# Cross-attention in single fp32 matmuls, with the layer normalisation applied on ScalarE

### Which function is being tuned?

```python
xn = (x - mean(x)) / sqrt(var(x) + 1e-5)
Q, K, V = xn @ Wq + bq, ctx @ Wk + bk, ctx @ Wv + bv      # split in 16 heads of 16
attn = softmax(Q @ K.T / sqrt(16))                        # L2: masked first
x = x + (attn @ V) @ Wo + bo
```

### What was edited?

In the three attention layers the operands of queries, scores and projection stay in fp32 and each of these is one matmul instead of three; the low parts, their VectorE instructions, and the splitting of weights and keys go. The masked key blocks on GpSimd are one tile instead of two. The normalised x is written by ScalarE (scale 1/std, bias -mean/std) after the head exponentials of unit 1, not by VectorE; GpSimd computes the bias with two small multiplications. Unit 1 stays head by head. The bias row of the projection stays in fp32r.

```diff
@@ class Norm, pool_rstd @@
         g.tensor_tensor(self.rstd[:, p, :], self.ve[:, p, :], self.c.neg_half[:, :], ALU.pow).then_inc(self.rstd_done, 1)
+        if self.on_act:
+            g.wait_ge(self.rstd_done, upto(b, 1))
+            g.tensor_tensor(self.shift[:, p, :], self.mv[:, p, :, 0], self.rstd[:, p, :], ALU.mult).then_inc(self.shift_done, 1)
+            g.wait_ge(self.shift_done, upto(b, 2, 1))
+            g.tensor_tensor(self.shift[:, p, :], self.shift[:, p, :], self.c.minus_one[:, :], ALU.mult).then_inc(self.shift_done, 1)
+
+    def act_xn(self, a, b, p, free):
+        a.wait_ge(self.shift_done, upto(b, 2))
+        if second(b):
+            free(a)
+        for t in range(TB):
+            a.activation(self.xn[:, p, t, :], self.c.x[:, b * TB + t, :], ACT.Identity, scale=self.rstd[:, p, t:t + 1],
+                         bias=self.shift[:, p, t:t + 1]).then_inc(self.xn_done, 1)
...
@@ attention, TensorE: queries @@
-                        last = split3(pe, c.ps[:, F_BANK, m * S:(m + 1) * S], [w[:, k, m * P:(m + 1) * P] for w in wq_s],
-                                      [x[:, k, :] for x in xt], k == 0, k == KC - 1)
+                        last = pe.matmul(c.ps[:, F_BANK, m * S:(m + 1) * S], wq[:, k, m * P:(m + 1) * P], xt[:, k, :],
+                                         start=k == 0, stop=k == KC - 1)
@@ scores @@
-                for i, (a, b_) in enumerate(((0, 0), (0, 1), (1, 0))):
-                    for q, bank in enumerate(banks):
-                        rows = slice(q * P // 2, (q + 1) * P // 2)
-                        last = pe.matmul(c.ps[:, bank, 0:QUAD], qt[a][rows, p, m, t * P:(t + 1) * P],
-                                         k_diag[b_][rows, p, m, :, :], start=not masked and i == 0, stop=i == 2)
+                for q, bank in enumerate(banks):
+                    rows = slice(q * P // 2, (q + 1) * P // 2)
+                    last = pe.matmul(c.ps[:, bank, 0:QUAD], qt[rows, p, m, t * P:(t + 1) * P], k_diag[rows, p, m, :, :],
+                                     start=not masked, stop=True)
@@ project @@
-                        split3(pe, to, [x[:, m, t * P:(t + 1) * P] for x in ot], [w[:, m, :] for w in wo_s], m == 0, False)
+                        pe.matmul(to, ot[:, m, t * P:(t + 1) * P], wo[:, m, :], start=m == 0, stop=False)
...
@@ VectorE step (keys_low, x_low, q_low, o_low and the splits of the weights go with it) @@
-                if exists(e):
-                    o_low(e, 1)
...
-                if exists(g):
-                    norm.dve_xn(v, g, p, lambda v: v.wait_ge(norm.turned, upto(b, 1)))
...
-                if exists(g):
-                    x_low(g)
...
-                if exists(b):
-                    o_low(b, 0)
...
-                if exists(g):
-                    q_low(g, p)
...
@@ ScalarE step @@
                     exps(f, q, 1)
                     place_values(f, q)
+                if exists(g):
+                    norm.act_xn(a, g, p, lambda a: a.wait_ge(norm.turned, upto(b, 1)))
                 if exists(b):
                     keep(b, "unit2")
@@ GpSimd, diag @@
-                for to, part in zip(k_diag, kt):
-                    g_.tensor_tensor(to[:, p, :, :, :],
...
+                g_.tensor_tensor(k_diag[:, p, :, :, :],
```

More of the change, by code:

```diff
@@ L103, in __init__ @@
         self.neg_half = sb("neg_half", [P, 2], F32)
+        self.minus_one = sb("minus_one", [P, 2], F32)
         self.euler = sb("euler", [P, 16], F32)
@@ L806, with __init__ @@
 class Norm:
-    def __init__(self, core, name, ctx):
-        self.c = core
+    def __init__(self, core, name, ctx, on_act=False):
+        self.c, self.on_act = core, on_act
         sb, sem = (lambda n, s, d: core.sb(f"{name}_{n}", s, d, ctx)), (lambda n: core.sem(f"{name}_{n}", ctx))
@@ L822, in __init__ @@
         self.turned = sem("ln_turned")
+        if on_act:
+            self.shift = sb("ln_shift", [P, 2, TB], F32)
+            self.shift_done = sem("ln_shift_done")
     PER = 2 * TB + 1
@@ L898, in attention @@
         bias_col, bo_row = c.att_bias_col[name], sb("bo_row", [1, D])
-        norm = Norm(core, name, ctx)
-        wq_s = [sb("wq_hi", [P, KC, D], F32R), sb("wq_lo", [P, KC, D], F32R)]
-        wo_s = [sb("wo_hi", [P, KC, D], F32R), sb("wo_lo", [P, KC, D], F32R)]
+        norm = Norm(core, name, ctx, on_act=True)
         bo_rows = sb("bo_rows", [P, D], F32R)
-        kt = [sb("kt_hi", [P, KC, B * S2], F32R), sb("kt_lo", [P, KC, B * S2], F32R)]
-        k_diag = [sb("k_diag_hi", [P, 2, 2, HC // 2, S2], F32R), sb("k_diag_lo", [P, 2, 2, HC // 2, S2], F32R)]
+        kt = sb("kt", [P, KC, B * S2])
+        k_diag = sb("k_diag", [P, 2, 2, HC // 2, S2])
         v64 = sb("v64", [P, 2, 2, NP * 2 * DK])
         v13 = sb("v13", [HC * R13, 2, 2, P])
-        xt = [sb("xt_hi", [P, KC, S], F32R), sb("xt_lo", [P, KC, S], F32R)]
-        qt = [sb("qt_hi", [P, 2, KC, S], F32R), sb("qt_lo", [P, 2, KC, S], F32R)]
+        xt = sb("xt", [P, KC, S])
+        qt = sb("qt", [P, 2, KC, S])
         neg_max = sb("neg_max", [P, 2, U, HC])
@@ L917, in attention @@
         pt13 = sb("pt13", [HC * R13, 2, S])
-        ot = [sb("ot_hi", [P, KC, S], F32R), sb("ot_lo", [P, KC, S], F32R)]
+        ot = sb("ot", [P, KC, S])
         if masked:
@@ L922, in attention @@
         bias_ready, row_loaded = sem("bias_ready"), sem("row_loaded")
-        kt_banked, kt_hi_done, kt_done = sem("kt_banked"), sem("kt_hi_done"), sem("kt_done")
-        w_hi_done, w_split = sem("w_hi_done"), sem("w_split")
+        kt_banked, kt_done = sem("kt_banked"), sem("kt_done")
         v64_zero, rep_done, v_banked = sem("v64_zero"), sem("rep_done"), sem("v_banked")
         v64_done, v13_done = sem("v64_done"), sem("v13_done")
-        xt_hi_done, xt_done, q_banked = sem("xt_hi_done"), sem("xt_done"), sem("q_banked")
-        qt_hi_done, qt_done, ot_hi_done = sem("qt_hi_done"), sem("qt_done"), sem("ot_hi_done")
+        xt_done, q_banked = sem("xt_done"), sem("q_banked")
+        qt_done = sem("qt_done")
         k_diag_done = sem("k_diag_done")
@@ L977, in queries @@
                 pe.wait_ge(xt_done, upto(b, 1))
-                if isinstance(b, int) and b == 0:
-                    pe.wait_ge(w_split, 2)
                 for m in range(KC):
                     for k in range(KC):
-                        last = split3(pe, c.ps[:, F_BANK, m * S:(m + 1) * S], [w[:, k, m * P:(m + 1) * P] for w in wq_s],
-                                      [x[:, k, :] for x in xt], k == 0, k == KC - 1)
+                        last = pe.matmul(c.ps[:, F_BANK, m * S:(m + 1) * S], wq[:, k, m * P:(m + 1) * P], xt[:, k, :],
+                                         start=k == 0, stop=k == KC - 1)
                 last.then_inc(q_banked, 1)
@@ L989, in scores @@
                     pe.wait_ge(qt_done, upto(b, KC))
-                    pe.wait_ge(k_diag_done, upto(b, 2))
+                    pe.wait_ge(k_diag_done, upto(b, 1))
                 scores_read(pe, b, n - 2)
@@ L1121, in _ @@
             v.tensor_tensor(bo_rows[LO_ROW:LO_ROW + 1, :], bo_row[:, :], bo_rows[0:1, :].bitcast(F32), ALU.subtract).then_inc(bias_ready, 1)
[L1122 to L1157, removed]
             def max_shift(b, p, n):
@@ L1214, in step @@
                     sums(f, q, 1)
-                if exists(g):
-                    x_low(g)
                 if exists(f):
                     max_shift(f, q, 3)
-                if exists(b):
-                    o_low(b, 0)
-                if exists(f):
                     sums(f, q, 2)
-                if exists(g):
-                    q_low(g, p)
-            keys_low(0, KC)
             step(-LEAD, 0)
@@ L1229, in _ @@
                 v.memset(v64[:, i, :, :], 0.0).then_inc(v64_zero, 1)
-            keys_low(KC, NW)
             batches(v, step, LEAD - 1, TAIL)
@@ L1235, in _, with keys @@
             a.wait_ge(*c.loaded[name])
-            for raw_w, (hi, _) in ((wq, wq_s), (wo, wo_s)):
-                a.activation(hi[:, :, :], raw_w, ACT.Copy).then_inc(w_hi_done, 1)
-            def keys_high(w0, w1):
+            def keys(w0, w1):
                 for w in range(w0, w1):
@@ L1242, in keys_high @@
                     a.wait_ge(kt_banked, w + 1)
-                    a.activation(kt[0][:, m, n0:n0 + BW * S2], c.ps[:, 1 + w % 7, 0:BW * S2], ACT.Identity,
-                                 bias=bias_col[:, 1, m:m + 1]).then_inc(kt_hi_done, 1)
+                    a.activation(kt[:, m, n0:n0 + BW * S2], c.ps[:, 1 + w % 7, 0:BW * S2], ACT.Identity,
+                                 bias=bias_col[:, 1, m:m + 1]).then_inc(kt_done, 1)
             def exps(b, p, n):
@@ L1287, in keep_o @@
                     a.wait_ge(y_banked, upto(b - 1, 1))
-                a.activation(ot[0][:, m, :], c.ps[:, O_BANK, m * S:(m + 1) * S], ACT.Identity,
-                             bias=bias_col[:, 2, m:m + 1]).then_inc(ot_hi_done, 1)
+                a.activation(ot[:, m, :], c.ps[:, O_BANK, m * S:(m + 1) * S], ACT.Identity,
```

(23 more changed lines are left out.)

### Where does the old version spend its time?

How to read it: one execution, slowest core, us unless ns; L and a number is a source line. 1 busy time by engine, 2 the same in 40 slices (tenths; PEclk the granted TensorE clock), 3 DMA queues, 4 the chain that set the end, 5 groups by cost and what they waited for, 6 DMA issues and landing times. The chain is left out here.

```text
span 2425.1 us, 47184 instructions
## 1 busy us (share of the span) xinstructions
PE 1938.8 (80%) x14130; PEld 1662.8 (69%) x14130; DVE 1890.8 (78%) x4455; ACT 1107.9 (46%) x2985; POOL 1006.8 (42%) x1199
## 2 busy tenths in 40 slices
PE   3888466657888699999979998377777688887997
PEld 1767466655666499999966666267777566667997
DVE  2787799976999656565558887899999689986775
ACT  2343366664666433333336665122222266665554
POOL 0000122223666344444435555466666356652221
PEclk7998788897999899999989999589989899998998
DMA  5000000002000000000010000000000100000002
GB/s 165 1 0 0 18 1 0 0 1 66 1 0 0 18 1 1 0 0 0 1 37 1 0 0 1 17 1 0 0 0 0 35 1 0 0 1 1 0 0 70
DMA packets 27294, 26.63 MB, mean 11 GB/s; under 512 B 2545, under 2 KB 26437, under 8 KB 27205
## 3 DMA queue, kind: packets, MB, share of 16 engines
q1 hardware_dynamic: 27205, 25.54, 3.4%
HBM read 21.34 MB, written 4.19 MB: 11 GB/s over the span
## 5 line engine op out<-in xcount | busy, mean ns | idle before, releaser
L1365 POOL TENSOR_TENSOR L_prob<-L_raw,L_inv 128x512 f32<-128x512 f32 x192 | 204.8, 1067 | 290.2 <-DVE L_inv L1181 290.2
L1754 POOL TENSOR_TENSOR L1f_hid_lo<-L1f_hid,L1f_hid_hi 128x256 fp32r<-128x256 f32 x160 | 117.8, 741 | 221.2 <-ACT L1f_hid_hi L1715 221.2
L84 PE MATMUL ps<-L1f_xt_hi,L1f_w_hi 128*128 128x256 f32 x640 | 185.1, 289 | 0.3 <-DVE L1f_w_lo L1400 0.3
L1279 ACT ACTIVATE L_pt<-ps 128x512 f32<-128x512 f32 x192 | 114.7, 597 | 146.7 <-PE ps L1018 142.4
L84 PE MATMUL ps<-L1f_xt_hi,L1f_w_lo 128*128 128x256 f32 x640 | 180.9, 283 | 0.0
L84 PE MATMUL ps<-L1f_xt_lo,L1f_w_hi 128*128 128x256 f32 x640 | 180.9, 283 | 0.0
L1164 DVE TENSOR_REDUCE L_neg_max<-ps 128x8 f32<-128x616 f32 x192 | 152.5, 794 | 35.5 <-PE ps L1002 34.4
L1633 DVE TENSOR_TENSOR L1f_hid<-L1f_gate,ps 128x256 f32<-128x256 f32 x160 | 67.1, 420 | 140.6 <-ACT L1f_gate L1709 140.6
L1709 ACT ACTIVATE L1f_gate<-ps 128x256 f32<-128x256 f32 x160 | 61.5, 384 | 250.9 <-PE ps L84 250.9
L84 PE MATMUL ps<-L3f_xt_hi,L3f_w_hi 128*128 128x256 f32 x512 | 149.4, 292 | 5.5 <-DVE L3f_w_lo L1400 5.5
L1986 ACT ACTIVATE L3f_act<-ps,expert_b 128x256 f32<-128x256 f32 x256 | 107.3, 470 | 91.3 <-PE ps L84 91.3
(11 more groups left out here) (373 smaller groups left out, 7330.9 us busy)
## 6 DMA issues: line engine op xcount, KB each, us to landing
x_resid<-in_x SPq DMA_DIRECT2D x1, 4096.0 KB, 17.1
out_x<-x_resid SPq DMA_DIRECT2D x1, 4096.0 KB, 13.5
w_ffn<-in_w_t SPq DMA_DIRECT2D x2, 1024.0 KB, 8.8
w_ffn<-in_expert_w SPq DMA_DIRECT2D x2, 1024.0 KB, 7.2
ctx_t<-in_ctx_t SPq DMA_DIRECT2D x1, 1232.0 KB, 5.5
L0x_hq_tok<-in_ctx SPq DMA_DIRECT2D x1, 1232.0 KB
w_att<-in_W_qv SPq DMA_DIRECT2D x1, 1024.0 KB, 5.6
w_ffn<-in_experts_gate SPq DMA_DIRECT2D x2, 512.0 KB, 4.6
```

What stands on the lines that cost most here:

```text
L84: last = pe.matmul(out, lhs[a], rhs[b], start=start and i == 0, stop=stop and i == 2)
L1279: a.activation(pt[:, m, :, t * P:(t + 1) * P], c.ps[:, PT_BANK + n % 2, :].rearrange("p (i s) -> p i s", i=NP), ACT.Copy).then_inc(pt_done, 1)
L1365: g_.tensor_tensor(prob[:, n, 0:HC * C64].rearrange("p (h s) -> p h s", s=C64), src[:, :, 0:C64], by.broadcast_to([P, HC, C64]), ALU.mult)
L1754: g.tensor_tensor(hid_s[1][:, r, :], hid[:, r, :], hid_s[0][:, r, :].bitcast(F32), ALU.subtract).then_inc(hid_lo_done, 1)
```

### How long did it take before?

| what | value |
|---|---|
| median of 3 runs | 2430.16 us (2425.57 to 2430.78) |
| the profiled execution: its time, its span | 2426.81 us, 2425.1 us |
| TensorE busy (matmuls), share of span | 1938.8 us, 80% |
| VectorE busy | 1890.8 us, 78% |
| ScalarE busy | 1107.9 us, 46% |
| GpSimd busy | 1006.8 us, 42% |
| mean granted TensorE clock | 0.92 |
| scaling of probabilities (four per batch) in the stretch 650 to 770 us, inside L1 | 32, so 8 batches of 15.0 us |

### What was predicted before the run?

The prediction took a program-order loop through all engines as the bound; normalisation and the ended wait cancel, TensorE's saving gives 24 to 38 us, filling and draining perhaps 10 us more: 2393 us, range 2350 to 2434.

### Faster or slower?

The edit cost 0.94% of the run time.

The changed kernel takes 2449.18 us (median, 2446.43 to 2451.65) against 2427.86 us before: a ratio of 1.0094, 95% interval 1.0078 to 1.0109. It is slower by 21 us; the forecast was 2393 us.

What follows compares the result with a forecast made beforehand.

Steps and rivals of the forecast that it cites:

- The loop through all engines, not the busiest engine, sets the pace.: Attention layers, 48 batches of about 15 us: engines work in program order, so a loop through all of them repeats.
- The normalisation on ScalarE costs 0.84 us a batch, and the end of the wait for the low part of q, 0.87 us, cancels it.: On the loop: normalisation between head exponentials and transposes adds about 0.84 us; scores no longer wait 0.87 us; these cancel.
- fp32 gives TensorE back 1.3 us a batch, 0.5 to 0.8 us of it on the loop, 24 to 38 us in all.: Queries, projection and scores on TensorE: four fp32 matmuls take 1.0 us against 1.44 us for twelve single passes.
- It ends slower, at about 2460 us, if ScalarE's order is the limit.: Late normalisation delays transposes, attend and next evictions by 0.84 us, nothing won back, two more GpSimd steps; slower: chance 0.19.
- Filling and draining give 10 us.: Filling and draining three layers without splits of weights, keys, x and q gives perhaps 10 us more, an estimate.

### Why was the prediction wrong?

The forecast was 2393 us and the changed kernel took 2449 us. The main cause of the measured slowdown is the place of the normalisation on ScalarE. With the fp32 matmuls kept and the normalisation put back on VectorE the kernel took 2390.79 us, 58 us less than the changed one; with the normalisation moved alone and the three passes kept it took 2492.11 us, 67 us more than before. Without that move the change would have been faster by 1.4%. The second cause is fp32 itself, 31 us; the two together outweigh the 65 us that the low parts gave back.

Three steps lead from the kernel before to the changed one; each kernel on the way is a run of its own, and a step is a difference of medians:

| kernel | us | step | of it within the batches |
|---|---|---|---|
| before | 2425 | | |
| three passes over the high parts, no low parts, normalisation on VectorE | 2360 | -65: VectorE's low parts, the splits, the second key tile on GpSimd | -43 |
| fp32 in place of the three passes | 2391 | +31: fp32 on TensorE | +28 |
| normalisation on ScalarE (the changed kernel) | 2449 | +58 | +43 |

The 2449 was measured beside a kernel before of 2428 us, the others beside 2425; the steps keep their size within 3 us. The last column is read from the traces: the time from the first to the last addition to x in a layer, 45 batch distances in the three layers, is 661, 618, 646 and 689 us in all. For L1 the rows are, in the order of the table (count, ns, first and last start in us):

```profile
L1206 DVE TENSOR_TENSOR x_resid<-x_resid,ps x16: 670/677/689, 606.8 to 823.3; 128x512 f32 x12, 128x512 f32<-128x512 f32 x4
L1184 DVE TENSOR_TENSOR x_resid<-x_resid,ps x16: 673/678/689, 597.6 to 799.6; 128x512 f32 x12, 128x512 f32<-128x512 f32 x4
L1180 DVE TENSOR_TENSOR x_resid<-x_resid,ps x16: 669/677/689, 596.9 to 807.0; 128x512 f32 x12, 128x512 f32<-128x512 f32 x4
L1180 DVE TENSOR_TENSOR x_resid<-x_resid,ps x16: 673/677/689, 602.6 to 827.8; 128x512 f32 x12, 128x512 f32<-128x512 f32 x4
```

Point by point:

- *The loop through all engines, not the busiest engine, sets the pace.* Right for the changed kernel. VectorE's busy time in 200 us of L1 fell from 186 to 132 us and the batch grew from 15.0 to 15.8 us. The same instructions with the statistics and the normalisation moved to earlier places took 2394.24 us, 55 us less. With the normalisation back on VectorE it no longer holds: TensorE is then busy 189 to 191 of 200 us, and order gives little.
- *The normalisation on ScalarE costs 0.84 us a batch, and the end of the wait for the low part of q, 0.87 us, cancels it.* Right as a balance, and nearly in size. Within the batches leaving out the low parts gave back 43 us, 0.96 us a batch, and the normalisation cost 43 us, 0.96 us a batch. The trace shows the second directly: from the value copies to the eviction of the transposed x there are 1.86 us after and 0.69 us before, 1.17 us more. The 0.84 us came from the evictions of q, which read PSUM and have a pointer for the bias; the normalisation reads SBUF and has a pointer for the scale as well, and two of its instructions took 1.09 us. The runs do not part the two differences. The page "ScalarE: Activation LUTs" of the Trainium skill (under "What ACT_TABLE_LOAD costs") gives an activation with immediate scale and bias 186 ns and 0.833 ns a column, about 93 ns more for each pointer operand, and about 93 ns of overlap between neighbours; by it two with two pointers would take an estimated 1.08 us. The trace agrees.
- *fp32 gives TensorE back 1.3 us a batch, 0.5 to 0.8 us of it on the loop, 24 to 38 us in all.* This is the step that failed, in its sign. The prediction read a group of eight instructions lasting 1.99 us as eight fp32 matmuls of 0.25 us. They were four: the source issues four, and the trace has two instructions for each. An fp32 matmul of 256 columns takes 0.43 us (1.73 us for the four of the queries), three passes 0.36 us. With three passes over the high parts in place of fp32, and the rest as it was but for the rounding of the operands, the kernel was 31 us faster, 28 us of that within the batches, 0.62 us a batch. A gain of 24 to 38 us was thus a loss of 31, a swing of 55 to 69 us, and the miss was 56 us. This price was measured with the normalisation on VectorE; beside the normalisation on ScalarE it was not run. The page "FP8 and Floating Point Precision" of the Trainium skill (TensorE Precision Notes) says that true fp32 makes four passes through the array; the trace comes near it, 0.43 us being 3.6 times the 0.12 us of one pass.
- *It ends slower, at about 2460 us, if ScalarE's order is the limit.* The side and nearly the time came out, but its condition, that nothing is won back, did not hold: within the batches the low parts won back what the late normalisation cost, and fp32 on TensorE turned the balance. That 2449 lies near 2460 is in part luck.
- *Filling and draining give 10 us.* The size came out: within the batches the changed kernel is 28 us longer, its profiled span is 20 us longer (2444.7 and 2425.1 us), so about 9 us went outside them. It is the difference of two larger parts: by the same spans leaving out the low parts took 25 us there, fp32 added 1 and the normalisation on ScalarE 15.

Not settled: what the fall of TensorE's clock contributes with three passes. With the normalisation moved alone the granted clock was 0.53 for 3 us of one batch; in the changed kernel's stretch of L1 it was 1.00, so the 21 us do not need it.

### What carries over to other kernels?

Count the instructions that one matmul becomes before dividing a group's time: here one fp32 matmul was two rows and cost more TensorE time than three fp32r passes (0.43 us against 0.36 us), and what fp32 saved was the other engine's low parts. Work moved to an engine that is idle a third of the time is free only in one of its waits: behind the exponentials the normalisation cost 58 us, while statistics and normalisation placed earlier took 55 us off with the same instructions. Where two paths reach the same point within 0.3 us, shortening one of them shows almost nothing: the statistics, placed first alone, took 10 us off where 64 were expected. Look for the second path before trusting the sum.

### What did the runs show of the hardware?

- An fp32 matmul stands in the trace as two instructions; four matmuls of 256 columns started 0.43 us apart, at a granted clock of 1.00, against 0.12 us for an fp32r pass.
- TensorE's granted clock fell to 0.53 for 3 us, a microsecond after a wait of 1.83 us, in the kernel with three passes and the normalisation on ScalarE; over 200 us of L1 its mean was 0.96. With one pass in the changed kernel, where TensorE was idle 48 of 200 us in place of 22, the mean over 200 us of L1 was 0.87 in place of 1.00: less work for TensorE was in part worked off at the lower level.
- Two activations of 128x256 from SBUF with pointers for scale and bias took 1.09 us, two from PSUM with a bias pointer alone 0.84 us.
